# A scan's exponents by narrow selecting matmuls, one fold of the experts' sums, and another order at an image's beginning

### What does this kernel compute?

```python
dt = jax.nn.softplus(dt + dtb)
dA = jnp.exp(dt * -jnp.exp(Alog))
def step(h, inp):
    dA_t, dt_t, x_t, B_t, C_t = inp
    h = dA_t[:, :, None, None] * h + (dt_t[:, :, None] * x_t)[..., None] * B_t[:, None, None, :]
    y = jnp.einsum('bhdn,bn->bhd', h, C_t)
    return (h, y)
...
expert_out = jnp.einsum('bnd,edc->bnec', x, expert_w) + expert_b
gathered = jnp.take_along_axis(expert_out, top_i[..., None], axis=2)
return jnp.einsum('bnk,bnkc->bnc', top_p, gathered)
```

### Which lines change?

The target's running sums no longer come as rows by DMA. `decays` first multiplies the chunk's sums by a constant matrix of -1 and masks (`minus`), and then adds, for each of the 8 heads, a 128-column bf16 matmul whose weights are one column of `sel` broadcast to 128. At an image's beginning the first two convolutions come ahead of softplus, the step sizes are taken half by half between the projections' copies, and the split of the running sums goes through two cuts at a time. Experts' sums are folded from four to two on VectorE, and TensorE adds the last two while turning them. The diff, cut to its core:

```diff
+        minus = sb("minus", [P, 32, 32], BF16)
...
-            sp.wait_ge(selectors_made, 1)
-            sp.wait_ge(params_scaled, 1)
-            sp.dma_start(pairs_dram, shared[:]).then_inc(consts_stored, 16)
-            sp.dma_start(local_dram, local_first.rearrange("c r n -> c (r n)")).then_inc(consts_stored, 16)
-            sp.wait_ge(consts_stored, 32)
-
             def image(b, following):
-                sp.dma_start(shared[:], pairs_dram).then_inc(rows_prepared, 16)
-                for cut in range(CUTS):
-                    cols = slice(cut * CT, (cut + 1) * CT + (UT if cut == CUTS - 1 else 0))
-                    sp.wait_ge(cum_ready, b * CUTS + cut + 1)
-                    sp.dma_start(cum_dram[:, :, cols].rearrange("a n t -> (a n) t"), cum[0:96, cols]).then_inc(rows_prepared, 16)
-                sp.wait_ge(rows_prepared, (b + 1) * (16 * (CUTS + 1)))
-
-                def fetch_rows(j, g, i):
-
-                    at = g * UT + j * Q
-                    cols = slice(at, at + Q) if isinstance(g, int) else bass.ds(at, Q)
-                    sp.dma_start(pairs[i][96:99, :].rearrange("a (h t) -> a h t", h=NH),
-                                 cum_dram[:, i * NH:(i + 1) * NH, cols]).then_inc(rows_in[j], 16)
-
-                def store_powers(g, i):
-                    n = sp.snap(b * (NG * NBR) + g * NBR + i)
-                    sp.wait_ge(power_copied, HEAD + n + 1)
...
-                fetch_rows(0, 0, 0)
-                for k in range(NBR - 1):
-                    sp.wait_ge(decay_mm, HEAD + b * AHEAD + 2 * k + 1)
-                    fetch_rows(1, 0, k)
-                    fetch_rows(0, 0, k + 1)
-                with sp.Fori(0, NG - 1) as g:
+                with sp.Fori(0, NG) as g:
                     for i in range(NBR):
-                        store_powers(g, i)
-                        done = sp.snap(b * AHEAD + g * (2 * NBR) + 2 * (i + 3))
-                        sp.wait_ge(decay_mm, HEAD + done + 1)
-                        if i == 0:
-                            fetch_rows(1, g, 3)
-                        else:
-                            fetch_rows(1, g + 1, i - 1)
-                        fetch_rows(0, g + 1, i)
...
-                    weights, out = w_in[:, i, 616:648], px[i * 32:(i + 1) * 32, (t % 2) * TT:(t % 2 + 1) * TT]
+                    weights, out = w_in[:, i, 616:648], pyy[i * 32:(i + 1) * 32, (t % 2) * TT:(t % 2 + 1) * TT]
...
+                pe.wait_ge(staged, HEAD + (b * (NG + 1) + 1) * NBR)
+                project_x(0, 0, (0, 1), x_mm)
+                project_x(0, 0, (2,), bc_mm)
                 for t in range(NT):
                     if t >= 2:
                         pe.wait_ge(steps_copied, b * NT + t - 1)
@@ -549,11 +499,13 @@
                     if t >= 1:
                         pe.wait_ge(steps_copied, b * NT + t)
                         turn_steps(t - 1)
+                    if t == 1:
+                        pe.wait_ge(x_copied, HEAD + b * (CONVS + 1) + 1)
+                        project_x(1, 0, (0, 1), x_mm)
+                        pe.wait_ge(bc_copied, HEAD + b * CONVS + 1)
+                        project_x(1, 0, (2,), bc_mm)
                 pe.wait_ge(steps_copied, (b + 1) * NT)
                 turn_steps(NT - 1)
-                pe.wait_ge(staged, HEAD + (b * (NG + 1) + 1) * NBR)
-                project_x(0, 0, (0, 1), x_mm)
-                project_x(0, 0, (2,), bc_mm)
                 for half in range(2):
...
-                def decays(k, j, g, q, r):
+                def decays(k, j, g, q):
 
                     i = k % NBR
-                    pe.wait_ge(rows_in[j], r + 16)
                     pe.wait_ge(ebuf_ready, HEAD + q)
                     part = cum[:, bass.ds((g + k // NBR) * UT + j * Q, Q)]
                     for half in range(2):
-                        ins = mm(pd[:, half * 512:(half + 1) * 512], part, pairs[i][:, half * 512:(half + 1) * 512],
-                                 start=True, stop=True, skip_group_check=True)
+                        r = i * NH + half * 4
+                        mm(pd[:, half * 512:(half + 1) * 512], part,
+                           minus[:, r:r + 4, :].unsqueeze(3).broadcast_to([P, 4, 32, 4]),
+                           start=True, stop=False, skip_group_check=True)
+                        for h in range(4):
+                            ins = mm(pd[:, half * 512 + h * Q:half * 512 + (h + 1) * Q],
+                                     sel[:, r + h:r + h + 1].broadcast_to([96, P]), part[0:96, :],
+                                     start=False, stop=(h == 3), skip_group_check=True)
                     ins.then_inc(decay_mm, 1)
...
-                decays(0, 0, 0, b * AHEAD, b * ((NG * NBR + 1) * 16))
+                decays(0, 0, 0, b * AHEAD)
                 spread_decays(0, 0)
-                pe.wait_ge(x_copied, HEAD + b * (CONVS + 1) + 1)
-                project_x(1, 0, (0, 1), x_mm)
-                pe.wait_ge(bc_copied, HEAD + b * CONVS + 1)
-                project_x(1, 0, (2,), bc_mm)
                 turn_and_pair(0, 0, b * SILUS, b * AHEAD, b * (NG * NBR))
...
-                    mm(o, quarter_sum[h][:, 0, :], ident[:], start=False, stop=True).then_inc(comb_mm, 1)
+                    mm(o, quarter_sum[h][:, 0, :], ident[:], start=False, stop=False)
+                    mm(o, quarter_sum[h][:, 1, :], ident[:], start=False, stop=True).then_inc(comb_mm, 1)
...
+            af(minus[0:96, :, :], selbase[:].unsqueeze(2).broadcast_to([96, 32, 32]), ACT.Copy, scale=-1.0)
+            af(minus[96:P, :, :], after[96:P, 96:P].unsqueeze(1).broadcast_to([32, 32, 32]), ACT.Copy,
+               scale=NEVER).then_inc(selectors_made, 1)
...
-            def split_decays(cut, b):
-                cols = slice(cut * CT, (cut + 1) * CT)
-                act.wait_ge(cum_mm, b * CUTS + cut + 1)
-                af(cum[0:96, cols], (pyy, pd)[cut % 2][0:96, :], ACT.Copy).then_inc(cum_high, 1)
-                act.wait_ge(cum_rest, b * CUTS + cut + 1)
-                af(cum[32:64, cols], cr[cut % 2][32:64, :], ACT.Copy)
-                af(cum[64:96, cols], cr[cut % 2][64:96, :], ACT.Copy).then_inc(cum_mid, 1)
-                act.wait_ge(cum_low, b * CUTS + cut + 1)
-                af(cum[64:96, cols], cr[cut % 2][64:96, :], ACT.Copy).then_inc(cum_ready, 1)
+            def split_decays(cuts, b):
+
+                for cut in cuts:
+                    act.wait_ge(cum_mm, b * CUTS + cut + 1)
+                    af(cum[0:96, cut * CT:(cut + 1) * CT], (pyy, pd)[cut % 2][0:96, :], ACT.Copy).then_inc(cum_high, 1)
+                for cut in cuts:
+                    act.wait_ge(cum_rest, b * CUTS + cut + 1)
+                    af(cum[0:96, cut * CT:(cut + 1) * CT], cr[cut % 2], ACT.Copy).then_inc(cum_mid, 1)
+                for cut in cuts:
+                    act.wait_ge(cum_low, b * CUTS + cut + 1)
+                    af(cum[64:96, cut * CT:(cut + 1) * CT], cr[cut % 2][64:96, :], ACT.Copy).then_inc(cum_ready, 1)
...
-                for t in range(NT):
+                def copy_steps(t):
                     act.wait_ge(steps_mm, b * NT + t + 1)
                     if t >= 2:
                         act.wait_ge(dt_mm, b * NT + t - 1)
-                    af(xd[t % 2][:].rearrange("c q d -> c (q d)"), px[:, (t % 2) * TT:(t % 2 + 1) * TT], ACT.Copy).then_inc(steps_copied, 1)
-                for half in range(2):
-                    step_sizes(half, b)
+                    af(xd[t % 2][:].rearrange("c q d -> c (q d)"), pyy[:, (t % 2) * TT:(t % 2 + 1) * TT], ACT.Copy).then_inc(steps_copied, 1)
+
                 xl = act.snap(b * (CONVS + 1))
+                act.wait_ge(past_cleared, b + 1)
                 copy_x(0, 0, xl, b * CONVS, b * SILUS)
                 copy_bc(0, 0, b, b * CONVS, b * SILUS)
+                for t in range(2):
+                    copy_steps(t)
+                copy_x(1, 1, xl + 1, b * CONVS + 1, b * SILUS + 1)
+                copy_bc(1, 1, b, b * CONVS + 1, b * SILUS + 1)
+                copy_steps(2)
+                conv_tanh(0, b * CONVS, b * SILUS)
+                for t in range(3, NT // 2 + 1):
+                    copy_steps(t)
+                step_sizes(0, b)
+                copy_c(0, b * SILUS)
+                for t in range(NT // 2 + 1, NT):
+                    copy_steps(t)
+                step_sizes(1, b)
                 for half in range(2):
                     decay_factors(half, b)
-                    for cut in (2 * half, 2 * half + 1):
-                        split_decays(cut, b)
+                    split_decays((2 * half, 2 * half + 1), b)
+                act.wait_ge(cum_ready, (b + 1) * CUTS)
                 for i in range(NBR):
                     for t in range(2):
                         ins = af(skip_diag[i][t], ident[:], ACT.Copy, scale=skip[:, i, t:t + 1])
                 ins.then_inc(skip_made, 1)
-                conv_tanh(0, b * CONVS, b * SILUS)
```

(147 more changed lines are left out.)

### What does the profiler show before the change?

The page is one execution under the profiler, slowest core; times in us unless marked ns, Lnnn a source line. Parts: engine busy times, 40 slices in busy tenths (PEclk is TensorE's granted clock), DMA queues, the critical chain, the costliest instruction groups (busy, mean ns, idle before and its releaser), DMA issues.

```text
span 9304.4 us, 203706 instructions
## 1 busy us (share of the span) xinstructions
PE 7641.9 (82%) x58428; PEld 4734.3 (51%) x58428; DVE 8049.0 (87%) x14655; ACT 5104.6 (55%) x12218; POOL 1489.2 (16%) x2378
## 2 busy tenths in 40 slices
PE   5888778887788877888778887788877888778887
PEld 3655345553455534655345553455534655355553
DVE  6999679996799967999679996799967999679996
ACT  5666246652566525665256652566525665256652
POOL 1111111111111121111211112111121110211102
PEclk9999899998899989999899998899988999899998
DMA  1000000000000000000000000000000000000000
GB/s 36 2 2 9 22 15 2 2 9 23 14 2 2 9 24 14 2 2 9 24 14 2 2 9 25 13 2 2 10 25 12 2 2 12 23 12 2 2 13 23
DMA packets 153927, 101.29 MB, mean 11 GB/s; under 512 B 102529, under 2 KB 137097, under 8 KB 150793
## 3 DMA queue, kind: packets, MB, share of 16 engines
q1 hardware_dynamic: 153096, 93.07, 3.4%
HBM read 67.40 MB, written 25.62 MB: 10 GB/s over the span
## 4 chain that ended last, share of the span: by engine, by line
DVE 49%; issue 27%; PE 17%; DVEq 4%; ACT 2%; POOL 0%; ACTq 0%; SPq 0%; DMA 0%; POOLq 0%
DVE arena L1204 12%; DVE mix L1276 5%; DVE wide L1245 4%; DVE arena L1215 4%; DVE xd L1263 3%; DVE wide L1243 3%; DVE zg L1299 3%; PE px L745 3%; DVE state L1282 2%; PE pd L830 2%; DVE gm L1260 2%; DVE arena L1339 2%; PE px L503 1%; DVE mix L1516 1%; DVE mix L1166 1%
## 5 line engine op out<-in xcount | busy, mean ns | idle before, releaser
L1204 DVE SCALAR_TENSOR_TENSOR arena<-pre,conv_w,arena 128x256 f32<-128x256 f32 x4752 | 2160.9, 509 | 37.2 <-ACT arena L917 32.9
L439 POOL TENSOR_TENSOR arena<-state,dec 128x128 f32<-128x128 f32 x1024 | 508.8, 505 | 5762.1 <-DVE state L1282 5285.7
L982 ACT ACTIVATE ebuf<-pd 128x1024 f32<-128x1024 f32 x1032 | 1054.6, 1022 | 496.0 <-DVE mix L1276 496.0
L1276 DVE SCALAR_TENSOR_TENSOR mix<-ebuf,gm 128x1024 f32<-128x1024 f32 x1024 | 1247.6, 1218 | 0.0
L536 PE MATMUL px<-ust,w_in 128*128 128x256 f32 x3216 | 886.6, 387 | 0.0
L662 PE MATMUL pyy<-mix,xd 128*32 128x128 f32 x16384 | 660.7, 279 | 227.4 <-DVE mix L1276 227.3
L581 PE MATMUL pd<-shared,cum 128*128 128x512 bf16 x2064 | 621.0, 383 | 155.1 <-DMA shared<-cum_dram 155.1
L1263 DVE TENSOR_TENSOR xd<-pt,wd 128x512 f32<-128x512 f32 x1024 | 697.3, 681 | 0.0
L536 PEld LDWEIGHTS px<-ust,w_in 128*128 128x128 f32 x3216 | 620.8, 194 | 87.4 <-issue 0.4
L662 PEld LDWEIGHTS pyy<-mix,xd 128*32 128x32 f32 x16384 | 385.7, 109 | 520.4 <-DVE mix L1276 361.9
L977 ACT ACTIVATE btok<-pt 128x64 f32<-128x64 f32 x1032 | 219.5, 213 | 738.1 <-PE pt L593 738.0
(11 more groups left out here) (255 smaller groups left out, 15464.9 us busy)
## 6 DMA issues: line engine op xcount, KB each, us to landing
arena<-in_x SPq DMA_DIRECT2D x9, 2048.0 KB, 9.1
shared<-cum_dram SPq DMA_DIRECT2D x1032, 6.0 KB
zg<-in_x SPq DMA_DIRECT2D x64, 256.0 KB, 2.9
out<-br SPq DMA_DIRECT2D x128, 128.0 KB, 1.7
shared<-pairs_dram SPq DMA_DIRECT2D x8, 1024.0 KB, 5.2
power_dram<-power SPq DMA_DIRECT2D x512, 1.0 KB
cum_dram<-cum SPq DMA_DIRECT2D x24, 192.0 KB, 2.1
shared<-local_dram SPq DMA_DIRECT2D x8, 576.0 KB, 3.4
```

The lines of the kernel that those rows point to most:

```text
L982: af(ebuf[:].rearrange("c h t -> c (h t)"), pd[:], ACT.Exp).then_inc(ebuf_ready, 1)
L1204: ins = v.scalar_tensor_tensor(o, pre[k % 2][:, t, r:r + UT], conv_w[:, i, t, r:r + 1], o, ALU.mult, ALU.add)
L1276: v.scalar_tensor_tensor(mix[j][:], ebuf[:], 1.0, gm[j][:].unsqueeze(1).broadcast_to([P, NH, P]), ALU.min, ALU.mult).then_inc(mix_ready, 1)
```

### What were the times without the change?

| | us |
|---|---|
| median of 3 runs | 9310.81 (9303.68 to 9321.1) |
| the profiled execution, its own time | 9306.26 |
| its span | 9304.4 |
| TensorE (PE) busy | 7641.9 (82%) |
| its weight loads (PEld, beside PE) | 4734.3 (51%) |
| VectorE (DVE) busy | 8049.0 (87%) |
| ScalarE (ACT) busy | 5104.6 (55%) |
| GpSimd (POOL) busy | 1489.2 (16%) |
| mean granted TensorE clock, share of full | 0.949 |

### Faster or slower?

Change in run time: +1.8%.

The changed kernel took 9483.35 us (median of 4 runs, 9457.28 to 9484.47) against 9315.02 us of the kernel before (median of 4 runs too, one more than in the table above): ratio 1.0175, 95% interval 1.0155 to 1.0196. It is slower, by 168 us.

What follows compares the result with a forecast made beforehand. TensorE was to take over from VectorE as the bound in the scan and the experts' loop: 9311 + 100 (scan) - 140 (images' beginnings) - 60 (experts) = 9211 us. Predicted 9210 us, range 9060 to 9420 us.

Steps and rivals of the forecast that it cites:

- The cost of a set of narrow matmuls: Scan: eight narrow matmuls add 0.43 us a set, 0.55 if weight loads show; two sets a unit, 0.86 to 1.1 us.
- The slack of TensorE: Scan: TensorE waits 0.63 us a unit for VectorE's mix; the added matmuls exceed that by about 0.25 us.
- The loop's boundaries absorb some of it: Scan: the loop's boundaries take up part of the 0.25 us a unit, leaving 100 us lost in all.
- An image's beginning: Before the first pair product: filled idle time, overlapped steps and no DRAM trip save 17 us an image, 140 over eight.
- The experts: Experts' loop: second fold goes, TensorE becomes the bound near 2.8 us a block; 0.24 us times 256 saves 60 us.
- The rival named in the forecast: Scan: narrow matmuls cost 0.1 us, not 0.054, so it grows 420 us, to about 9530 us; chance of slower 0.26.

### Why was the prediction wrong?

The forecast was 9210 us and faster; the kernel took 9483 us, 1.75% slower than the 9315 us before. The main cause is the narrow matmuls in the scan, which cost 387 us where 100 us had been put down: with them alone left out the kernel took 9110 us, and its scan 759.5 us an image as before the change. They cost in two ways, and the forecast had only one. (A unit is one of the scan's 64 steps of an image. The last 56 run in a loop of 7 passes with 8 units each, so there are 6 boundaries an image at which TensorE branches back.)

- **The cost of a set of narrow matmuls: right.** It was put at 0.43 us, from the columns of the wide ones, and at 0.55 us if the weight loads show. In the changed kernel a set of exponents takes 0.88 us where it took 0.43, so the eight narrow matmuls add 0.45 us. The weight loads do not show: with one 512-column matmul for each four narrow ones a unit inside the loop took 12.06 us instead of 12.10. No run shows the 0.55.
- **The slack of TensorE: mis-sized.** The forecast took 0.63 us of waiting for VectorE's mix, before the outputs' matmuls, from one unit. That was one of the longer waits: over the scan they came to 227 us in 512 units, 0.44 us each. With 0.90 us added, 0.46 us are over, not 0.25, and that is what a unit inside the loop grew by (11.62 to 12.10 us). At 57 units an image this makes 27 us, 0.48 x 57 x 8 = 219 us in all (with the boundaries' 176 us below that is 395 us, near the 387 us of the scans). The kernel with nearly the same columns but a short loop body shows this part alone: its scan took 785.9 us, 27 us more than before.
- **The loop's boundaries absorb some of it: the step that failed.** In the changed kernel the units with a boundary absorbed nothing: they grew from 13.64 to 17.31 us, 3.67 x 6 x 8 = 176 us. The added matmuls bring two instructions each into TensorE's queue (weight load and matmul), and a pass through the loop's body grew from 1749 to 1991 instructions. With up to 1749 traced instructions the body is not fetched again once its first pass has run; with 1797 and more it is fetched in every pass (9 packets of instructions in each, where there were none). At the boundary TensorE then stood still, for 2.44 us in one pass of the third image, and the granted clock fell to half behind 43 of the 48 pauses, mostly for 6.8 us. Two runs show that it is the length and not the busy time: the kernel before with 240 more instructions in TensorE's loop body and no more matmuls took 9472 us, its boundaries 17.78 us; the change with a body of 1607 instructions and nearly the same columns took 9339 us, its boundaries 13.23 us. So with a body that is kept the boundaries did absorb the added matmuls (13.23 against 13.64 us), and only there.
- **An image's beginning: right in the main.** 17 us less an image were forecast, with what two things would cost taken off: TensorE's wait for staged tokens and a projection ahead of the steps. From the first step's matmul to the first pair product 17.5 us went (82.6 to 65.1 us), but the projection ahead of the steps (2.92 us) stands before that stretch, and the turn from one image to the next grew from 2.5 to 5.2 us, 19 us in all. That leaves 121 us instead of 140. The wait for staged tokens shows only once, 22.6 us ahead of the first image, whose steps began 7 us earlier all the same. Which of the changes at the beginning gave how much was not tried apart; TensorE's wait for the rows from DRAM ahead of the first exponents, 155 us over the eight images, is gone, and in its place it waits 48 us for ScalarE's last split.
- **The experts: right in kind and near in size.** TensorE was to become the bound near 2.8 us a block; a block passes every 2.78 us, 99.8 to 90.7 us an image, 73 us instead of 60. It isn't TensorE alone: every second block VectorE waits 1.10 us for GpSimd's fold.
- **The rival named in the forecast**, narrow matmuls at 0.1 us each and 9530 us, came near the measured time by luck: the matmuls were as cheap as hoped (0.45 us for eight), and the time was lost to a slack smaller than assumed and to the fetching of instructions. Nor does its sum come out: 0.97 us over the slack in each of 512 units is 497 us, not 420.

The Trainium skill, in "Runtime: NRT & Kernel Launch", section "Instruction fetch mechanics", states that an engine's instructions lie in a small memory that is refilled in blocks of 16 KiB (256 instructions), that TensorE's holds 2048, and that a taken branch to a target outside a window of two blocks stalls until the block has come. The traces agree on the blocks (10.19 MB in 622 packets are 16.4 KB each) and on the stall behind the branch (2.44 us). On the window the measurement decides: a body of 1749 traced instructions, near seven blocks by that count, ran in pass after pass without a fetch. On the 2048 the runs here settle nothing: a body of 1797 traced instructions was fetched again in each pass, but in 9 packets, which by the page's 256 instructions a block gives an estimate of 2304 instructions.

How the 176 us divide between the pause and the slower clock was not tried apart. In the changed kernel the units at the 5 boundaries with the clock at full took 14.4 to 14.9 us and those at the 43 with it at half 16.3 to 18.2 us, so the greater part went with the clock. With the 512-column matmuls the pauses were as long, but the clock fell at 28 boundaries only, and the boundary's unit took 15.95 us in the mean. Why the clock fell behind some pauses and not behind others of the same length is open.

### What carries over to other kernels?

Before adding instructions to a loop that an engine runs many times, count that engine's instructions in one pass and look at the page's row of instruction packets: if they are fetched once and kept, a few more can turn this into a fetch in every pass, and no busy share tells of it. Take the slack of an engine from the sum of its waits over the stage, divided by the units, not from one wait that stands in the window. When matmuls added to a loop cost time, ask which of the two costs it is, since the cures differ: fewer columns for the busy time, fewer instructions or a shorter body for the fetches.

### What did the runs show of the hardware?

- TensorE's loop body was kept up to 1749 traced instructions and fetched anew in each pass from 1797 on. With about 240 instructions more than before and no more matmuls a scan took 23 us longer (781.5 against 758.7 us).
- A pause of TensorE of 2 to 3.6 us at the boundary was followed in 119 of 144 cases (three kernels of 48 boundaries) by a granted clock of half (1.2 of 2.4 GHz) for 3.4 to 10.2 us, in which it was busy (6.79 of 7 us in one case); at boundaries with pauses of about 0.9 to 1 us it stayed at full in 140 of 144.
- Matmuls of 128 bf16 columns, each with weights of its own, cost about as much as the same columns in one: 0.45 us for eight.
- 30 more instructions a unit that wait on a semaphore long reached, in TensorE's queue, did not lengthen the units inside the loop (11.53 against 11.62 us).
